# A five-stage residual block: prologue and step order rewritten, and the last neighbour sums moved to TensorE

**Profiler page.** The page is one execution under the profiler, slowest core; times in us unless marked ns, Lnnn a source line. Parts: engine busy times, 40 slices in busy tenths (PEclk is TensorE's granted clock), DMA queues, the critical chain, the costliest instruction groups (busy, mean ns, idle before and its releaser), DMA issues.

```text
span 309.1 us, 4914 instructions
## 1 busy us (share of the span) xinstructions
PE 275.8 (89%) x1322; PEld 210.8 (68%) x1330; DVE 232.0 (75%) x362; ACT 173.2 (56%) x293; POOL 195.9 (63%) x157
## 2 busy tenths in 40 slices
PE   5876967889898999899989998999999999999960
PEld 1333555578676887788768876887788876888840
DVE  4672669796959975897679777977797869874366
ACT  1226354945585577746775568556945594465220
POOL 2221036586259955997399839993899469935632
PEclk9767799999999999999999999999999999999995
DMA  7799252030023016300830064006400530012023
GB/s 232 293 250 397 65 119 68 1 74 13 0 75 97 1 61 164 102 2 1 219 106 0 0 188 135 0 0 170 137 16 0 158 98 0 0 71 68 0 102 104
DMA packets 15923, 27.71 MB, mean 90 GB/s; under 512 B 4786, under 2 KB 9266, under 8 KB 15650
## 3 DMA queue, kind: packets, MB, share of 16 engines
q1 hardware_dynamic: 15186, 27.26, 29.6%
q10 hardware_dynamic: 720, 0.24, 0.3%
HBM read 19.10 MB, written 4.19 MB: 75 GB/s over the span
## 4 chain that ended last, share of the span: by engine, by line
PE 62%; DVE 18%; ACT 9%; issue 7%; DMA 2%; DVEq 1%; SPq 0%; ACTq 0%
PE rb L331 7%; PE rb L333 7%; PE rb L332 7%; PE ob L331 6%; PE ob L332 6%; PE ob L333 6%; PE xb L331 4%; PE xb L333 3%; PE xb L332 3%; DVE lb L966 3%; DVE w_sum L987 3%; ACT xb L630 3%; PE tb L473 3%; PE ob L342 2%; PE tb L447 2%
## 5 line engine op out<-in xcount | busy, mean ns | idle before, releaser
L699 ACT ACTIVATE hid_hi<-rb 128x512 fp32r<-128x512 f32 x64 | 38.1, 597 | 62.3 <-PE rb L333 62.2
L1167 POOL TENSOR_TENSOR wi_lo<-w_sum,wi_hi 128x512 fp32r<-128x512 f32 x32 | 40.8, 1295 | 45.5 <-ACT wi_hi L706 45.5
L993 DVE SCALAR_TENSOR_TENSOR hid_lo<-rb,hid_hi 128x512 fp32r<-128x512 f32 x64 | 43.8, 685 | 26.4 <-ACT hid_hi L699 26.3
L1167 POOL TENSOR_TENSOR wo_lo<-w_sum,wo_hi 128x512 fp32r<-128x512 f32 x32 | 48.2, 1527 | 24.1 <-ACT wo_hi L706 24.1
L331 PE MATMUL ob<-hid_hi,wo_hi 128*128 128x512 f32 x128 | 52.3, 408 | 1.7 <-DVE hid_lo L993 1.0
L331 PE MATMUL rb<-x_hi,wi_hi 128*128 128x512 f32 x128 | 50.3, 393 | 2.2 <-POOL wi_lo L1167 1.3
L332 PE MATMUL ob<-hid_lo,wo_hi 128*128 128x512 f32 x128 | 50.2, 392 | 0.0
L333 PE MATMUL ob<-hid_hi,wo_lo 128*128 128x512 f32 x128 | 50.0, 391 | 0.0
L332 PE MATMUL rb<-x_lo,wi_hi 128*128 128x512 f32 x128 | 50.0, 390 | 0.0
L333 PE MATMUL rb<-x_hi,wi_lo 128*128 128x512 f32 x128 | 49.9, 390 | 0.0
L331 PEld LDWEIGHTS ob<-hid_hi,wo_hi 128*128 128x128 f32 x128 | 24.1, 188 | 8.6 <-issue 2.7
(11 more groups left out here) (154 smaller groups left out, 553.5 us busy)
## 6 DMA issues: line engine op xcount, KB each, us to landing
scratch<-xT_dram SPq DMA_DIRECT2D x8, 512.0 KB, 6.3
xn<-xn_dram SPq DMA_DIRECT2D x8, 512.0 KB, 4.1
x_next<-x SPq DMA_DIRECT2D x16, 224.0 KB, 2.6
out_dram<-scratch SPq DMA_DIRECT2D x7, 512.0 KB, 2.6
la_raw<-la_expert_dram SPq DMA_DIRECT2D x8, 320.0 KB, 4.0
lb_raw<-lb_expert_dram SPq DMA_DIRECT2D x8, 320.0 KB, 5.0
wc_raw<-wc_dram SPq DMA_DIRECT2D x8, 256.0 KB, 2.6
wi<-wi_dram SPq DMA_DIRECT2D x1, 1024.0 KB, 8.7
```

The costliest lines, as they stand in the source:

```text
L699: act.activation(hid_hi[:, k % 2, :], rb[k % 2][:, :], ACT.Relu).then_inc(s["hid_hi_done"], 1)
L993: v.scalar_tensor_tensor(out=hid_lo[:, k % 2, :], in0=rb[k % 2][:, :], scalar=0.0, in1=hid_hi[:, k % 2, :].bitcast(F32), op0=ALU.max, op1= ...
L1167: pool.tensor_tensor(wfold(FOLDS[i], "lo"), w_sum[:, i % WS, :], wfold(FOLDS[i], "hi").bitcast(F32), ALU.subtract).then_inc(s["w_lo_done"], 1)
```

**Old kernel.**

- median of 3 runs: 310.31 us (309.34 to 311.6)
- profiled execution: 310.95 us, span 309.1 us
- busy, of the span: PE 89%, DVE 75%, POOL 63%, ACT 56%
- mean granted TensorE clock: 0.96

**Reference program.**

```python
def reference(x, ...):
    # layer 0: attn_in = tanh(h @ W1 + b1); scores = attn_in @ v          (A = 64)
    #          p = softmax over l of scores[l], masked by the sample's type (l<=j, l>=j or l!=j)
    #          pooled = (p @ h) / count of unmasked l
    x = x + _L0_cond_ref(x, L0_cond_W1, L0_cond_b1, L0_cond_v, itok_B_0_2)
    # layer 1: x @ W[cat] + b[cat], W[cat] 256x256 chosen per sample
    x = x + _L1_cond_ref(x, itok_B_0_30, L1_cond_W, L1_cond_b)
    # layer 2: relu(x @ (wi + LoRA)) @ (wo + LoRA), F = 1024, LoRA = common + expert of the sample, rank 16 each
    x = x + _L2_cond_ref(x, itok_B_0_7, L2_cond_wi, L2_cond_wo, ...)
    # layer 3: z_x * (second difference over features) + z_y * (second difference over tokens) + z_r * y * (1 - y)
    x = x + _L3_cond_ref(x, condB_zX[:, None], condB_zY[:, None], condB_zR[:, None], 1, 1)
    return x
```

**Change tried.** The zero matmuls that open the kernel stay twelve. What differs:

- Prologue: `b1v`, `types` and the common LoRA rows are loaded by ScalarE's queue; the expert's LoRA, `wc`, `wi` and `wo` go ahead of the later `xT`. Each engine's list has a new order. The maxima of samples 0 and 1 reach other partitions from the float32 `rowmax` alone, without the three bfloat16 parts. The first two folds use the `rb` banks.
- Step 0 takes `score(3)`, the transposition `score_rows(1)` and the scans for samples 2 to 7.
- Every step: ScalarE and VectorE round and split the next sample's first LoRA half between `hidden` 0 and 1 (before: around `hidden` 2 and 3); `linear`, `round_carry` and `exps` come after `hidden` 2.
- End: the sums over neighbouring features of the last sample come from matmuls with a scaled matrix `nbr_end` instead of six transfers within the chip; so do the token sums of its second half.

```diff
 sync
             load_xT(0)
             sp.dma_start(w1[:, :, :], w1_d).then_inc(s["ld_w1"], 16)
+            sp.dma_start(ids[:, :], ids_d).then_inc(s["ld_ids"], 16)
             load_xT(1)
-            sp.dma_start(b1v[:, :], b1v_d).then_inc(s["ld_w1"], 16)
-            sp.dma_start(ids[:, :], ids_d).then_inc(s["ld_ids"], 16)
             load_xn(0, 0)
...
 tensor
             keep_warm(12)
-            pe.wait_ge(s["ld_w1"], 32)
+            pe.wait_ge(s["ld_w1"], 16)
             project(0)
             score_rows(0)
             score(0)
+            logits(0)
+            spread_blocks()
+            spread_rows()
+            carry_sums(0, 0)
             project(1)
-            spread_maxima(0)
-            project(2)
-            carry_sums(0, 0)
-            logits(0)
-            score(1)
             pool_block(0, 0)
             pool_block(0, 1)
-            project(3)
+            score(1)
+            fold(0, FOLDS[0])
             pool_block(0, 2)
             pool_block(0, 3)
-            score(2)
+            fold(0, FOLDS[1])
             for j in range(J):
                 turn(0, j)
-            score(3)
-            score_rows(1)
-            fold(0, FOLDS[0])
-            fold(0, FOLDS[1])
+            project(2)
             layer1(0)
             fold(0, FOLDS[2])
             fold(0, FOLDS[3])
+            score(2)
+            project(3)
...
+            def neighbours_last():
+                pe.wait_ge(s["nbr_done"], 1)
+                for c in (1, 0):
+                    pe.wait_ge(s["end_x3"], 2 - c)
+                    mm = pe.matmul(tb_[:, c, :], nbr_end[:, c, :], x3[:, 1 - c, :], start=True, stop=c == 0)
+                mm.then_inc(s["end_near"], 1)
+                for to, at in ((slice(1, S), slice(0, S - 1)), (slice(0, S - 1), slice(1, S)), (slice(0, 1), slice(1, 2)),
+                               (slice(S - 1, S), slice(S - 2, S - 1))):
+                    mm = pe.matmul(tb_[:, 1, to], nbr_end[:, C, :], x3[:, 1, at], start=False, stop=to.start == S - 1)
+                mm.then_inc(s["end_near"], 1)
...
 scalar, step
                 relu_hidden(b, 0)
+                if not first and not last:
+                    round_lora(n, 0)
                 relu_hidden(b, 1)
...
-                if not first:
+                split_w(b, 6)
+                split_w(b, 7)
+                if last:
                     linear(b - 1)
-                    split_w(b, 6)
-                    split_w(b, 7)
...
+                relu_hidden(b, 2)
+                if not first:
+                    linear(b - 1)
                 round_carry(n)
                 exps(n)
-                relu_hidden(b, 2)
-                round_lora(n, 0)
...
 vector, step
                 split_hidden(b, 0)
+                if not first and not last:
+                    split_lora(n, 0)
+                split_hidden(b, 1)
...
-                split_lora(n, 0)
-                split_hidden(b, 3)
-                split_lora(n, 1)
...
 vector, finish_last
-                for c in (1, 0):
-                    v.wait_ge(s["end_y"], 3 * (c + 1))
-                    link(v.scalar_tensor_tensor(out=t_quad[:, c, :], in0=t_y[:, c, :], scalar=z_y, in1=t_quad[:, c, :],
-                                                op0=ALU.mult, op1=ALU.add))
-                    v.wait_ge(end_shifted[c], SHIFTS // C * 16)
-                    v.scalar_tensor_tensor(out=t_out[:, c, :], in0=x3_next[:, c, :], scalar=z_x, in1=t_quad[:, c, :],
-                                           op0=ALU.mult, op1=ALU.add).then_inc(s["out_done"], 1)
+                for c, sums in enumerate((t_quad, t_lin)):
+                    v.wait_ge(s["end_near"], c + 1)
+                    v.tensor_tensor(t_out[:, c, :], tb_[:, c, :], sums[:, c, :], ALU.add).then_inc(s["out_done"], 1)
```

More of the change, by code:

```diff
@@ L104, in build @@
         diagmask = sb("diagmask", [P, B, P], BF16)
-        m3 = [sb(f"m3{g}", [P, S + J], BF16) for g in range(2)]
+        m3 = sb("m3", [P, S + J], BF16)
         scol = [sb(f"scol{g}", [P, J, 3 * Q]) for g in range(2)]
@@ L151, in build @@
         x3_next = sb("x3_next", [P, C, S])
+        nbr = sb("nbr", [P, C, P])
+        nbr_end = sb("nbr_end", [P, C + 1, P])
         xT = scratch[:, :].rearrange("p (r c s) -> p r c s", r=XR, c=C)
@@ L157, in build @@
         rowbuf = [x2[:, :, :, :].rearrange("p a c s -> p (a c s)"), scratch[:, 0:4 * S]]
-        rowmax = sb("rowmax", [P, S + J])
+        srow1 = scratch[:, 4 * S:5 * S]
+        rowmax = [sb(f"rowmax{g}", [P, S + J]) for g in range(2)]
         rest = sb("rest", [3 * Q, S + J])
@@ L176, in build @@
         x3_done quad_done out_done dve_step den_step prod_done
-        zeros_done warm_zero end_out end_x3 end_lin end_y end_stored xn_ones ones_done lora_hi_done lora_done
-        wc_res_done wc_lo_done w_lo_done srow_step mid_done mid_placed rowmax_done sel_f_done
+        zeros_done warm_zero ld_nbr nbr_done end_out end_x3 end_lin end_y end_near end_stored xn_ones ones_done lora_hi_done lora_done
+        wc_res_done wc_lo_done w_lo_done srow_copied srow_step mid_done mid_placed rowmax_done sel_f_done
         row_types y_done near_done shifted diag_first diag_rest stored""".split()
         s = {n: sem(n) for n in names}
-        end_shifted = [sem(f"end_shifted{c}") for c in range(C)]
         ld_xT = [sem(f"ld_xT{i}") for i in range(XR)]
@@ L209, in wfold, with fold_bank @@
             return {"raw": wo, "hi": wo_hi, "lo": wo_lo}[part][:, 2 * f[1]:2 * f[1] + 2, :].rearrange("p k d -> p (k d)")
+        def fold_bank(n, i):
+            return rb[i % 2] if isinstance(n, int) and n == 0 and i < 2 else tb_[:, i % 2, :]
         def near_features(eng, b):
@@ L257, in _ @@
             sp.dma_start(w1[:, :, :], w1_d).then_inc(s["ld_w1"], 16)
+            sp.dma_start(ids[:, :], ids_d).then_inc(s["ld_ids"], 16)
             load_xT(1)
-            sp.dma_start(b1v[:, :], b1v_d).then_inc(s["ld_w1"], 16)
-            sp.dma_start(ids[:, :], ids_d).then_inc(s["ld_ids"], 16)
             load_xn(0, 0)
+            sp.wait_ge(s["ld_ids"], 16)
+            load_mask(0)
+            load_lora(0)
             load_xT(2)
             load_xT(3)
-            sp.wait_ge(s["ld_ids"], 16)
-            load_mask(0)
+            load_wc(0, 0)
+            sp.dma_start(wi[:, :, :], wi_d).then_inc(s["ld_wi"], 16)
+            sp.dma_start(wo[:, :, :], wo_d).then_inc(s["ld_wo"], 16)
             load_xT(4)
             load_xT(5)
[L268 to L272, removed]
             load_xT(6)
+            load_xn(1, 1)
             load_xT(7)
-            sp.dma_start(wo[:, :, :], wo_d).then_inc(s["ld_wo"], 16)
             for b in range(1, B):
                 load_mask(b)
-            load_xn(1, 1)
+            sp.dma_start(nbr[:, :, :], nbr_d).then_inc(s["ld_nbr"], 16)
             def shifts(half):
@@ L317, in _ @@
             for c in range(C):
[L318 to L322, removed]
+                sp.wait_ge(s["out_done"], B + c)
                 sp.dma_start(out_d[B - 1, :, c, :], t_out[:, c, :]).then_inc(s["end_stored"], 16)
@@ L363, in score_rows, with spread_blocks, spread_rows, spread_maxima @@
                 mm.then_inc(s["turned"], 1)
[L365 to L379, removed]
+            def spread_blocks():
+                pe.wait_ge(s["srow_step"], 3)
+                blocks = rowmax[0][:, S:S + J]
+                for b in GROUPS[0]:
+                    pe.matmul(tb_[:, 0, b * J:(b + 1) * J], sel_f[:, b, :], blocks, start=True, stop=True)
+                pe.matmul(tb_[:, 0, B * J:(B + 1) * J], sel_f[:, 2, :], blocks, start=True, stop=True).then_inc(s["spread_mm"], 1)
+            def spread_rows():
+                pe.matmul(tb_[:, 1, :], sel_f[:, 2, :], rowmax[0][:, 0:S], start=True, stop=True).then_inc(s["spread_mm"], 1)
+            def spread_maxima():
+                pe.wait_ge(s["m3_done"], 1)
+                pe.wait_ge(s["mid_placed"], 1)
+                pe.wait_ge(s["sel_done"], 1)
                 pe.wait_ge(s["x2_done"], C * 2)
                 pe.wait_ge(s["x2_lo_done"], C * 2)
-                blocks = m3[g][:, S:S + J]
-                for b in GROUPS[g]:
+                blocks = m3[:, S:S + J]
+                for b in GROUPS[1]:
                     pe.matmul(xb[1][:, b * J:(b + 1) * J], sel[:, b, :], blocks, start=True, stop=True)
                 pe.matmul(xb[1][:, B * J:(B + 1) * J], cb[:, CB_CSEL:CB_CSEL + P], blocks, start=True, stop=True)
-                pe.matmul(xb[0][:, :], cb[:, CB_CSEL:CB_CSEL + P], m3[g][:, 0:S], start=True, stop=True)\
+                pe.matmul(xb[0][:, :], cb[:, CB_CSEL:CB_CSEL + P], m3[:, 0:S], start=True, stop=True)\
                     .then_inc(s["spread_mm"], 1)
@@ L394, in carry_sums @@
                     pe.wait_ge(s["xn_ones"], 1)
-                if isinstance(n, int) and n in (0, 2):
-                    pe.wait_ge(s["coef_raw_done"], group(n) + 1)
+                if isinstance(n, int) and n == 2:
```

(177 more changed lines are left out.)

96 lines of the change are left out of this document (52 added, 44 removed).

**Outcome.** The edit cost 3.6% of the run time.

The changed kernel takes 322.05 us (median; 321.02 to 322.99), the kernel before 310.96 us on the same chip: 1.036 times as long, with an interval of 1.031 to 1.042. The span of the profiled execution is 320.7 us, against 309.1.

The account below looks back on a forecast made before the run. Three stretches were taken to bound the kernel: a prologue of hand-offs between engines, steps bound by PE, and an end without PE. Gains of 2 + 2 + 4 + 3 = 11 us gave 299.5 us, range 294.5 to 305.

Parts of the forecast that it names:

- the regular steps: Steps after step 0: rounding between hidden 0 and 1 removes PE's 0.8 us wait if the load has landed; gain 4 us.
- the strongest way to slower: LoRA load lands after its rounding's new place, stalling every step by a microsecond; about 314 us, chance of slower 0.03.
- The prologue: Start to first hidden matmul, 46.25 us before: new order brings it to about 45; gain 1 to 4 us, likeliest 2.
- Step 0: First step: PE's 2.08 us wait for the LoRA split goes, as the split comes earlier; gain 2 us.
- The end: After the first sum at 298.20 us: float32 matmuls replace transfers and four DVE passes; gain 3 us.
- The four terms: Counted gains over the whole kernel: prologue 2, step 0 2, regular steps 4, end 3; 11 us in all.

**Why the prediction was wrong.**

**The main cause.** The change moved the rounding of the next sample's LoRA rows to a place in ScalarE's list that comes about 4 us ahead of their landing, and left their load behind the store of the previous result in SyncE's list. ScalarE works through its list in order, so it stood 18.8 us over steps 2 to 6 until the rows had landed, with the eviction of hidden 1 (its copy out of PE's result buffer) behind it; PE waited 11.9 us for hidden 1, and these five steps took 174.17 us instead of 159.34. That is 14.8 us, more than the 11 us that the whole kernel lost. With nothing changed but the load, asked for ahead of the store, the kernel took 303.07 us instead of 322.05 and the five steps 154.74 us. With the move alone put into the kernel before, that kernel took 331.12 us instead of 309.84. That the new place as such holds up hidden 1 is ruled out by the first of the two.

**The step that failed** was the one on the regular steps: "Rounding between hidden 0 and 1 removes it if the load has landed by then", counted as a gain of 4 us. The condition was false in five of six steps, and the term came out as a loss of 14.8 us in them. Where the condition was made true, by the earlier load, the five steps took 4.6 us less than before the change: the size of the gain was right, its condition was not. The late landing was named as the strongest way to slower, with a stall of one microsecond a step and 314 us in all, and the chance of slower was put at 3%. ScalarE's stall was 3.8 us a step on average. The trace of before could have settled it (SyncE, then ScalarE):

```profile
147.89 0.55 SPq L248 DMA_DIRECT2D la_raw<-la_expert_dram  x1
148.53 0.54 SPq L248 DMA_DIRECT2D lb_raw<-lb_expert_dram  x1
```

```profile
150.13 0.60 ACT L699 ACTIVATE hid_hi<-rb 128x512 fp32r<-128x512 f32 x1 [1.09 <-PE rb L333]
...
156.97 0.51 ACT L693 ACTIVATE la<-la_raw,cf 128x256 fp32r<-128x256 f32 x1
```

There the rows are asked for at 147.89 and 148.53 us and take 4.0 and 5.0 us to land (medians), so the second lands near 153.5; hidden 0 is evicted by 150.73. A rounding put there would stand for almost 3 us; in the changed kernel stalls of up to 4.03 us came. That subtraction was not done. The old place, at 156.97, had 3.5 us to spare.

**Step 1 had no store ahead of its load**, because there was no earlier sample to store, and it took 32.87 us against 32.72: the same order without the stall.

**The clock added to the wait.** Of the 14.8 us in steps 2 to 6, 10.5 are more idle time of PE (4.76 us before, 15.29 after) and 4.3 more busy time (154.58 and 158.88) with the same matmuls. In one of these steps PE's granted clock was 0.50, the lower of its two levels, 1.2 GHz, in the 3.1 us after a gap of 2.67 us, and 1.00 in the 22.5 us behind that; matmuls started 0.43 us apart instead of 0.23. By the Trainium skill, "TensorE: Matmul & The Clock Gate", Part 1, the array runs at half or at full rate, by how busy it has lately been; 0.50 and 1.00 agree. The length of the gap alone doesn't tell: behind one of 2.39 us, which ended at 230.24 us, the clock was 1.00 (229.9 to 233.2 us), and behind one of 2.11 us in step 0 it was 0.50 (51.0 to 54.0 us).

**The prologue was right in direction and too small.** The prediction walked the new order with slow projections, to a first hidden matmul at 45 us, or 42 with fast ones, and counted 2 us. It came at 39.03, a gain of 7.2 us. The walk went astray at its slow clock: from the pooling to the first layer 1 it allowed 12 us (27 to 39), and 8.2 passed (24.75 to 32.98), with a granted clock of 1.00. The four projections of the kernel after:

```profile
7.79 1.94 PE L343 MATMUL rb<-scratch,w 128*64 128x512 f32 x8 [1.32 <-DMA scratch<-xT_dram]
...
22.19 2.63 PE L343 MATMUL rb<-scratch,w 128*64 128x512 f32 x8
...
29.99 1.94 PE L343 MATMUL ob<-scratch,w 128*64 128x512 f32 x8
...
37.16 1.94 PE L343 MATMUL ob<-scratch,w 128*64 128x512 f32 x8
```

They sum to 8.45 us; before they took 3.58, 1.94, 3.68 and 3.68 us, 12.88 in all. The new lists also leave PE fewer gaps: 7.9 us of idle time in the prologue, after 11.8. It varies: in the kernel with the earlier load, whose prologue has the same order, the first projection took 2.68 us and the first hidden matmul came at 41.49.

**Step 0 was wrong in sign**: a gain of 2 us was counted, from a wait of PE for the LoRA split that the earlier split would remove, and step 0 took 45.19 us instead of 39.06. That wait, 2.08 us, went; waits of 2.11 us for the copy of the score rows and of 2.99 us for the split of the second LoRA half came, and step 0 took over 1.6 us of matmul work from the prologue. The prediction counted neither. How much each costs isn't settled: with step 0's LoRA work put back later, beside the earlier load, its trace shows step 0 at 42.86 us instead of 44.56, while the medians, 304.29 and 303.07 us, are not told apart.

**The end was right**: 3 us were counted and 2.7 came. PE and VectorE in the kernel after:

```profile
313.37 1.95 PE L534 MATMUL tb<-x,nbr_end 128*128 128x512 f32 x4 [0.28 <-DVE x L1097]
315.17 2.21 PE L538 MATMUL tb<-x,nbr_end 128*128 128x511 f32 x8
```

```profile
312.54 1.29 DVE L1097 TENSOR_TENSOR x<-ob,x 128x512 f32<-128x512 f32 x2 [1.22 <-PE ob L334]
...
317.42 0.69 DVE L1109 TENSOR_TENSOR scratch<-tb,scratch 128x512 f32<-128x512 f32 x1 [0.21 <-PE tb L538]
```

The float32 matmuls ran at the fast clock, 1 us for each 512 columns, and the last VectorE operation ended 5.6 us after the first sum began (312.54 to 318.11), where it had taken 8.5 us.

**The sum.** The four terms, 11 us off the 310.31 us, give 299.3 rather than 299.5 us, which changes nothing. With the earlier load the kernel came to 303.07 us, inside the stated range of 294.5 to 305; in part this is luck, since its trace shows a prologue 2.8 us better than was counted (41.49 us) and a step 0 worse by 7.5 (44.56 us).

**What to carry to other kernels.**

Before moving an operation earlier in an in-order list, subtract: when do its inputs land in the trace, and when does the engine reach the new place? If the input lands later, the engine stands with everything behind it in its list: here a move meant to save PE a wait of 0.8 us a step cost it one of up to 2.7 us. A load behind a store that has to wait is asked for only when the store is, so move a load together with its consumer: here the load, put ahead of the store, turned a loss of 11 us into a gain of 7.

**What the runs showed of the hardware.**

A VectorE operation of 128x256 elements with two SBUF inputs, the split of `la`, took 0.48 us while GpSimd was idle (157.32 us, kernel after). It took 2.14 us when it started at 172.66 us, just behind the start of a GpSimd operation that ran from 172.63 to 174.51 us (the changed kernel with rounding and splitting put back behind hidden 2). It reads as waiting and then running, not as running slower. By the Trainium skill, "SBUF — State Buffer", section "SBUF: two separate sides", such an operation and one of GpSimd that reads SBUF exclude each other for the whole instruction; this pair agrees, as 1.85 us of waiting leave 0.29 us of the 2.14, no more than the operation took alone. So do two more: 1.32 us at 157.93 us of the kernel before, where a GpSimd operation ended at 158.97, leave 0.28 us, and 0.73 us at 182.23 us with the earlier load, where one ended at 182.68, leave 0.28 us.

The same first projection took 1.94, 2.68 and 3.42 us, at granted clocks of 1.00, 0.70 and 0.54, in three kernels whose lists are alike up to there, with idle times of 1.32, 2.03 and 2.41 us ahead of it. The first hidden matmul came at 39.03, 41.49 and 41.06 us, so what the prologue gains changes by some 2 us.
